# A four-stage vision tower: second attention on 64x64 tiles with exponents from PSUM, Newton roots, straight code, and a new order of lattice products

**Profiler page.** One profiled execution on the slowest core, in us unless ns is written; L12 is line 12 of the kernel. 1 busy time (PEld: TensorE's weight loads), 2 busy tenths in 40 slices (PEclk: granted clock), 3 DMA queues, 4 the chain that ended last, 5 costly groups with the idle time before them and its releaser, 6 DMA issues.

```text
span 2288.6 us, 42684 instructions
## 1 busy us (share of the span) xinstructions
PE 2171.9 (95%) x15312; PEld 1650.6 (72%) x15344; DVE 1585.6 (69%) x2673; ACT 1144.9 (50%) x2231; POOL 552.9 (24%) x616
## 2 busy tenths in 40 slices
PE   6999999999999999999999999998998998999697
PEld 4777777777777777777777777765556676776465
DVE  4666666666666666666666667756666798998566
ACT  2555555555555555555555555545663343444365
POOL 3100000100100100010010011016774565666433
PEclk9999999999999999999999999999997999999799
DMA  3000000000000000000000000000000000000000
GB/s 96 3 3 2 4 2 3 4 2 3 4 2 3 3 2 3 3 2 3 2 4 3 2 4 2 1 1 1 2 0 1 1 2 2 1 2 1 1 8 13
DMA packets 58009, 11.56 MB, mean 5 GB/s; under 512 B 55136, under 2 KB 56864, under 8 KB 57632
## 3 DMA queue, kind: packets, MB, share of 16 engines
q1 hardware_dynamic: 57887, 9.89, 2.5%
HBM read 8.83 MB, written 1.05 MB: 4 GB/s over the span
## 4 chain that ended last, share of the span: by engine, by line
PE 68%; issue 12%; DVE 9%; POOL 7%; ACT 3%; SPq 0%; POOLq 0%; DVEq 0%; DMA 0%; ACTq 0%
PE bank L936 21%; PE bank L929 14%; PE bank L931 14%; PE bank L921 6%; PE bank L913 2%; PE bank L1130 1%; DVE rope_s L2323 1%; DVE p_max L2267 1%; DVE zT L2320 1%; DVE p_sum L2284 1%; DVE p_sc L2274 1%; POOL p_sc L735 1%; POOL q_rms L785 1%; PE bank L1285 1%; POOL q_sq L735 1%
## 5 line engine op out<-in xcount | busy, mean ns | idle before, releaser
L1962 DVE SCALAR_TENSOR_TENSOR prod_bd<-bank,neg_b,abar 128x450 f32<-128x450 f32 x684 | 468.3, 685 | 441.1 <-PE bank L936 429.0
L1491 ACT ACTIVATE ah_sb<-bank 128x450 f32<-128x450 f32 x684 | 373.3, 546 | 632.7 <-PE bank L931 632.4
L936 PE MATMUL bank<-ah_sb,w_s 128*128 128x450 f32 x1368 | 628.4, 540 | 0.0
L929 PEld LDWEIGHTS bank<-mix,h_sb 128*128 128x128 f32 x2736 | 466.1, 189 | 192.8 <-issue 178.3
L929 PE MATMUL bank<-mix,h_sb 128*128 128x150 f32 x2736 | 581.3, 294 | 0.7 <-ACT h_sb L1487 0.7
L931 PE MATMUL bank<-mix,h_sb 97*128 97x150 f32 x2736 | 574.7, 291 | 0.0
L1487 ACT ACTIVATE h_sb<-bank 128x512 f32<-128x512 f32 (+1 forms) x684 | 406.3, 595 | 65.2 <-PE bank L921 38.7
L931 PEld LDWEIGHTS bank<-mix,h_sb 97*128 97x128 f32 x2736 | 436.5, 190 | 0.0
L921 PE MATMUL bank<-w_hl,y_hl 128*128 128x512 f32 (+1 forms) x684 | 423.5, 620 | 7.2 <-DVE y_hl L1954 7.2
L1971 DVE TENSOR_REDUCE sT<-prod_bd 128x900 f32 (+1 forms) x342 | 372.6, 1089 | 40.5 <-DVE prod_bd L1962 16.2
L583 POOL COPY pT<-p_sc 75x144 f32<-75x144 f32 x172 | 51.8, 329 | 1032.3 <-PE bank L913 1026.3
(11 more groups left out here) (348 smaller groups left out, 2676.3 us busy)
## 6 DMA issues: line engine op xcount, KB each, us to landing
p_sc<-in_x_dram SPq DMA_DIRECT2D x42, 56.2 KB, 2.0
p_sc<-in_x_dram SPq DMA_DIRECT2D x44, 28.1 KB, 2.3
lat_w<-in_lat_w_dram SPq DMA_DIRECT2D x1, 1024.0 KB, 4.9
vw<-in_q_w_dram SPq DMA_DIRECT2D x1, 1024.0 KB, 5.4
out_dram<-hN SPq DMA_DIRECT2D x8, 128.0 KB, 1.9
rows<-in_rows_dram SPq DMA_DIRECT2D x1, 516.0 KB, 3.6
pT<-in_w_blocks_dram SPq DMA_DIRECT2D x1, 512.0 KB
vw<-in_e_w_dram SPq DMA_DIRECT2D x1, 512.0 KB, 5.3
```

Source lines behind the costliest of these rows:

```text
L929: nc.tensor.matmul(ah_ps[pair][:, at:at + 2 * V], h0_sb[:, k % 2, 0, chans], mix[:, 0], start=(q == 0), stop=False, skip_group_check=True)
L936: nc.tensor.matmul(z_ps[pair][:, 0:PAIR_V], w1_s[:], ah_sb[:, pair, :], start=True, stop=True).then_inc(z_done, 1)
L1491: nc.scalar.activation(ah_sb[:, pair, :], ah_ps[pair][:, 0:PAIR_V], ACT.Copy).then_inc(ah_ready, 1)
L1962: vec.scalar_tensor_tensor(prod[:, k % 2, pair].rearrange("p (j v) -> p j v", v=V), z_ps[pair][:, 0:PAIR_V].rearrange("p (j v) -> p j v", ...
```

**Old kernel.**

- time, median of 3 (lowest to highest): 2293.44 us (2290.63 to 2295.67)
- the profiled execution's own time: 2290.73 us
- its span: 2288.6 us
- granted TensorE clock, mean: 0.979
- busy in the span: PE 2171.9, DVE 1585.6, ACT 1144.9, POOL 552.9 us
- busy in 50 us of the second attention (1850 to 1900 us): PE 47.31, DVE 46.18, POOL 33.55, ACT 20.81 us
- busy in 50 us of the lattice stage (1600 to 1650 us): PE 46.53, POOL 37.37, DVE 34.46, ACT 31.86 us
- busy in 50 us of the MLP stage (2150 to 2200 us): PE 38.11, DVE 28.28, ACT 26.61, POOL 14.67 us

**Computes.**

```python
h = tok(x)                                  # (64, 64, 64)
h = layernorm(h + attention(h, Wq, bq, Wk, bk, Wv, bv))
h = layernorm(h + lattice_ffn(h, gate_w, lattice_weights, out_w, out_b, ln_g, ln_b))
# L1 attention: 16 query heads of 64, one key/value head, 64 rows a batch
q = x @ wq.T; k, v = split(x @ wkv.T)
q = rmsnorm(rope(q), q_norm_w); k = rmsnorm(rope(k), k_norm_w)
scores = einsum('bqgtd,bqgsd->bqgts', q, k) / 8      # causal mask on each 64x64 block
out = softmax(scores) @ v                            # 16 heads
h = layernorm(h + out @ wo.T)
h = layernorm(h + moe_gelu(h, ...))                  # top 2 of 8 experts
```

**Patch.** In the second attention the keys stay as they are (no block-diagonal copy), and each matmul of scores takes 64 of the contraction rows and writes 64 rows: 32 matmuls of 64 columns a block instead of 16 of 128. Even and odd heads go to one bank each. The value projection is four matmuls of 64x64 weights and 512 columns a block instead of two with 128x128 weights, and the norms of the queries are written in halves of 64 rows. DVE no longer subtracts: POOL forms minus maximum times root, and ACT takes the exponentials straight from PSUM, one instruction a head (16 a block) with scale and bias. The roots of the query norms come from an integer guess and three Newton steps on POOL instead of powers. The rotation's second product is written back to PSUM, and the maxima of a block stand ahead of the sums of the block before. Parts of the key norm and of the output's layernorm move from DVE and ACT to POOL. The queries run two pairs further ahead. In the lattice stage the product of a unit stands ahead of the next spread on PE. The hardware loops of the lattice stage, the second attention and the MLP stage are written out as straight code.

```diff
+            def q_root(c, par):
+
+                pool.wait_ge(q_rms_in, c + 1)
+                for step in range(NEWTON_STEPS):
+                    order(pool.tensor_tensor(q_root_t, q_root_y, q_root_y, ALU.mult))
+                    order.wait()
+                    order(pool.tensor_tensor(q_root_t, q_root_t, q_var[:], ALU.mult))
+                    order.wait()
+                    order(pool.tensor_scalar(q_root_t, q_root_t, -0.5, 1.5, ALU.mult, ALU.add))
+                    order.wait()
+                    to = q_rms2[par] if step == NEWTON_STEPS - 1 else q_root_y
+                    order(pool.tensor_tensor(to, q_root_y, q_root_t, ALU.mult))
+                    order.wait()
+                pool.tensor_scalar(q_neg2[par], q_rms2[par], -1.0, None, ALU.mult).then_inc(q_rms_out, 1)
+
+            def exp_bias(c, par, j):
                 if j == 0:
-                    pool.wait_ge(q_rms_in, c + 1)
-                if not first:
-                    pool.wait_ge(att2_dr_ready, c * CHUNK_BLOCKS + (j - CHUNK_BLOCKS + 1))
...
-            def scale(c, j):
-
-                pool.wait_ge(q_rms_out, c * CHUNK_BLOCKS + (j + 1))
-                pool.wait_ge(att2_d_ready, c * CHUNK_BLOCKS + (j + 1))
-                pool.tensor_tensor(heads(j), heads(j), over_keys(q_rms[:, j * HEADS:(j + 1) * HEADS]),
-                                   ALU.mult).then_inc(att2_dr_ready, 1)
+                    pool.wait_ge(q_rms_out, c + 1)
...
+            def key_finish(f, first=False):
+                pool.wait_ge(k_rms_in, f + 1)
+                pool.sem_inc(pool_gate, 1)
+                order(pool.tensor_scalar(k_var[:], k_var[:], 1.0 / D, EPS_RMS, ALU.mult, ALU.add))
+                order.wait()
+                order(pool.tensor_tensor(k_rms[:], k_var[:], half_neg[:, 0:CHUNK_BLOCKS], ALU.pow))
+                if not first:
+                    pool.wait_ge(kT_done, f)
+                order.wait()
+                for n in range(2):
+                    ins = pool.tensor_tensor(w2x[:, :, n], k_t[:], per_block(k_rms[:]), ALU.mult)
+                ins.then_inc(k2_ready, 1)
...
+            def phase(b, j):
+                exp_bias(b, b % 2, j)
+                if j == 0 and b > 1:
+                    out_norm(b - 2)
+                if j == 2 and b + 1 < CHUNKS:
+                    key_finish(b + 1)
+                if j == 3 and b + 1 < CHUNKS:
+                    q_root(b + 1, (b + 1) % 2)
+                if b > 0 or j >= 1:
+                    softmax_divide(*lag(b, j, 1))
+                if j == 0 and b + 1 < CHUNKS:
+                    key_square(b + 1)
+                if j == 2 and b > 0:
+                    out_rows(b - 1)
...
+                        before, n = (c, i - 1) if i > 0 else (c - 1, DOUBLES - 1)
+                        pe.wait_ge(z_ready, dve_z(before, n))
+                        if on_pool(n):
+                            pe.wait_ge(zp_ready, pool_z(before, n))
+                        lattice(par if i > 0 else 1 - par, n)
                     if i + 2 < DOUBLES or front:
                         pe.wait_ge(z_ready, dve_z(c, i))
                         if on_pool(i):
...
-                            pe.wait_ge(zp_ready, pool_z(before, n))
-                        lattice(par if i > 0 else 1 - par, n)
...
-            with pe.Fori(1, CHUNKS // 2 - 1) as i:
+            for i in range(1, CHUNKS // 2 - 1):
                 lattice_step(i * 2 + 1, 1, True, True)
                 lattice_step(i * 2 + 2, 0, True, True)
...
+                    pe.wait_ge(att2_e_ready, n)
+                pe.sem_inc(pe_gate, 1)
                 for half in range(2):
-                    mm(bank[4 + half][:], ident_bf[:], mask_bf[:], start=True, stop=False,
-                       skip_group_check=True)
+                    for h in range(2):
+                        at = slice(h * SEQ, (h + 1) * SEQ)
+                        mm(score_heads[h][half * SEQ:(half + 1) * SEQ, :], ident_bf[at, at], mask_bf[at, :],
+                           start=True, stop=False, skip_group_check=True)
                 for p in range(PAIRS):
-                    for b2 in range(2):
-                        toks = (2 * j + b2) * SEQ
-                        ins = mm(bank[4 + p // 4][b2 * SEQ:(b2 + 1) * SEQ, (p % 4) * P:(p % 4 + 1) * P],
-                                 qr[par][p][:, toks:toks + SEQ], flat(k_bd[par][:, 2 * j + b2]),
-                                 start=False, stop=(p % 4 == 3), skip_group_check=True)
+                    for half in range(2):
+                        for h in range(2):
+                            at = slice(h * D, (h + 1) * D)
+                            toks = slice((2 * j + half) * SEQ, (2 * j + half + 1) * SEQ)
+                            ins = mm(score_heads[h][half * SEQ:(half + 1) * SEQ, p * SEQ:(p + 1) * SEQ],
+                                     qr[par][p][at, toks], kT2[par][at, toks],
+                                     start=False, stop=(p == PAIRS - 1), skip_group_check=True)
                 ins.then_inc(att2_s_done, 1)
...
+            def value_proj(c, par, j, free=True):
+
+                if j == 0:
+                    pe.wait_ge(vT_ready, c + 1)
+                if free:
+                    pe.wait_ge(pT_ready, (c * CHUNK_BLOCKS + (j - 1)) * 2)
+                pe.sem_inc(pe_gate, 1)
+                for h in range(2):
+                    for r in range(2):
+                        at = slice(r * D, (r + 1) * D)
+                        ins = mm(values_ps[r][h * SEQ:(h + 1) * SEQ, :],
+                                 vT2[par][at, (2 * j + r) * SEQ:(2 * j + r + 1) * SEQ],
+                                 wo_w[at, h].rearrange("p a d -> p (a d)"), start=True, stop=True)
+                ins.then_inc(vw_done, 1)
...
-                if b2 == 0:
-                    pe.wait_ge(kbd_ready, c * 2 + 2)
-                elif b2 < CB - 1:
-                    pe.wait_ge(vw_ready, c * CB + b2)
-                mm(values_bank(b2)[:], flat(v_bd[par][:, b2]), flat(wo_w[:]), start=True,
...
                 for s2 in range(2):
-                    mm(bank[1 + s2][:], q_wh[:, s2, p * P:(p + 1) * P], xT_hl[:], start=True, stop=False)
-                    mm(bank[1 + s2][:], q_wl[:, s2, p * P:(p + 1) * P], xT_hl[:], start=False,
+                    if s2 == 1 and not first:
+                        pe.wait_ge(q_sum_ready, n)
+                    mm(bank[1 + s2][:], q_wh[:, s2, p * P:(p + 1) * P], mT_hl[par][:], start=True, stop=False)
+                    mm(bank[1 + s2][:], q_wl[:, s2, p * P:(p + 1) * P], mT_hl[par][:], start=False,
                        stop=True).then_inc(q_done, 1)
...
+                    pe.wait_ge(q_rms_in, c)
+                for j in range(CHUNK_BLOCKS):
+                    at = norm_at + j * HEADS + 2 * p
+                    for half in range(2):
+                        toks = j * P + half * SEQ
+                        ins = mm(bank[0][half * SEQ:(half + 1) * SEQ, at:at + 2], q_sq[:, p % 2, toks:toks + SEQ],
...
+                scores(b, par, j, not prev and j == 0)
+                if j < 3 and front:
+                    queries(f, 1 - par, 2 * j + 2)
+                if j == 3 and more:
+                    queries(f + 1, par, 0)
+                value_proj(b, par, j, prev or j >= 2)
+                if j == 2 and more:
                     chunk_T(f + 1)
-                weights_T(b, 2, 0)
-                weights_T(b, 2, 1)
-                if front:
-                    keys_T(f)
-                values_out(b, 2)
+                if j == 3 and front:
+                    keys_T(f, more)
+                if j < 3 and front:
+                    q_norms(f, 2 * j + 1)
+                    q_norms(f, 2 * j + 2)
+                if prev or j >= 2:
+                    values_out(*lag(b, j, 2))
+                if j < 3 and front:
+                    queries(f, 1 - par, 2 * j + 3)
+                if j == 3 and more:
+                    queries(f + 1, par, 1)
+                if j == 0 and front:
+                    keys(f, 1 - par)
+                if j == 1 and front:
+                    values_T(f, 1 - par)
+                if j == 2 and front:
+                    q_norms(f, 7)
+                if prev or j >= 1:
+                    weights_T(*lag(b, j, 1))
+                if j == 3 and more:
+                    q_norms(f + 1, 0)
+
+            def chunk(b, par, prev, front, more):
...
-            with pe.Fori(0, CHUNKS // 2 - 2) as i:
-                chunk_step(i * 2 + 1, True, True, 0)
-                chunk_step(i * 2 + 2, True, True, 1)
-            chunk_step(CHUNKS - 3, True, True, 0)
...
+            def softmax_exp(c, j, h):
+
+                act.wait_ge(att2_b_ready, (c * CHUNK_BLOCKS + j) * 2 + h + 1)
+                for p in range(PAIRS):
+                    at = 2 * p + h
+                    ins = go(p_sc[:, j % 2, at * SEQ:(at + 1) * SEQ], score_heads[h][:, p * SEQ:(p + 1) * SEQ],
```

(164 more changed lines are left out.)

454 lines of the change are left out of this document (146 added, 308 removed).

**Effect.** The kernel now needs 0.84% less time.

| | before | after |
|---|---|---|
| time, median | 2292.07 us (4 runs, 2290.63 to 2295.67) | 2273.76 us (4 runs, 2269.78 to 2275.73) |
| ratio, 95% interval | 1 | 0.9916 (0.9897 to 0.9934) |
| profiled execution's own time | 2290.73 us | 2269.78 us |
| its span | 2288.6 us | 2268.0 us |
| granted TensorE clock, mean | 0.979 | 0.968 |

A forecast was written before the change was run, and what follows sets the result against it. With no engine full, a ring of waits was to bound the second attention at about 43.5 us a chunk. Savings of 16 us (seven chunks), 8 (its loop edges) and 9 (other stages) gave 2293 - 33 = 2260 us, range 2228 to 2288.

The forecast's parts named there:

- the 33 us that were forecast: Whole kernel: the predicted total saving, 2293 - 33 = 2260 us.
- PE and DVE share the limit: Second attention before the change: in 50 us PE is busy 47.3 and DVE 46.2, so both limit it.
- The loop edge of the second attention, 8 us: Second attention: a loop edge costs about 6 us; removing the stage's edges saves about 8 us.
- The edges in the lattice and MLP stages and the new lattice order are worth perhaps 9 us together: Lattice and MLP stages: removing loop edges and reordering the lattice product and spread save perhaps 9 us together.
- the sum had 24: Second attention: seven chunks save 7 x 2.3 = 16 us and the stage's loop edges about 8 us.
- A ring remains, 10 to 11 us a block, about 43.5 us a chunk: Second attention: scores 1.9, maxima 1.4, rotation 2, sum and reciprocal 1.5, division 1.9, transposes 1.4 us and hand-overs bound a block.
- ACT's load: Second attention: 64 exponentials a chunk at 0.27 us, 17 us; ACT some 33 us in all, below the period.
- Some 2 us more in the block where POOL computes the roots: Second attention: the block with POOL's root operations takes some 2 us beyond the 10 to 11 us of a block.
- the strongest way to a slower kernel: Second attention: PE idles, its clock falls, POOL's 13 root operations delay divisions; 49 us a chunk, about 2305 us; slower 0.10.

**Why the prediction was right, and where it was not.**

The prediction was 2260 us with a range of 2228 to 2288, and faster; measured were 2273.76 us, ratio 0.9916 (0.9897 to 0.9934). The time lies in the range, and the direction was right; of the 33 us that were forecast 18 came.

**The main cause.** The largest part of the gain is the rewritten second attention: with the loops written out in both, its seven chunks fell from 45.2 us each to 42.8 on average. The gain of about 19 us (0.0084 of 2292) is the sum of three parts. Writing the loops out brings some 10 us: with that alone the kernel before took 2282.39 us, ratio 0.9956. The rewritten attention brings 14 to 16 us: with the lattice order put back the kernel after took 2266.11 us, ratio 0.9895, 0.0061 below straight code alone. The new lattice order takes about 5 us back (0.9916 against 0.9895, and 226.0 to 227.6 against 221.5 us of the stage in the traces). How the rewriting gains is in part argued. Both busy engines were relieved, DVE from 167 to 124 us in 180, PE from 172 to 154, and none is full any more; but it also changed the order of the work, and what each of its parts brings was not measured.

**"PE and DVE share the limit": right as far as it was tested.** Both tests stand on the kernel before in straight code. Taking 4 us a chunk from DVE alone brought 1.25 us a chunk: the seven chunks took 307.8 us instead of 317.1, about half of what the rewriting brings there (298.7 with the old lattice order). PE was then busy 176 of 180 us. Taking some 5 us a chunk from PE alone brought none (319.8 us, and ratio 1.0012 to the kernel before, against 0.9956 for straight code).

**The loop edge of the second attention, 8 us: right in kind and near in size.** I read 6 us for one edge from the same place in successive chunks and counted 8 us for the stage. Straight code alone gave 10 by the ratio (7 to 13), and 8 in the chunks of the traces. The jump back took PE's sequencer 3.77 us. PE stood still for 3.92 us, and then came a stretch at the lower level of the clock.

**"The edges in the lattice and MLP stages and the new lattice order are worth perhaps 9 us together": wrong, the step that failed.** No row carried it. The steady lattice chunks took 26.1 us with and without loops, the MLP stage 131 us in both kernels, and the jump back took PE 0.21 and 0.24 us there. The new order made a steady lattice chunk 27.3 us. In the two traces of before and after the lattice and the MLP stage lost 3.3 us together instead of bringing 9, and the sum had no term for the way into the second attention and for its last chunk, which lost another 3.1. That is about the 14 us by which the forecast was too low; the seven chunks gave 23.8 us where the sum had 24. The uniform lattice chunks could be read in the trace of before.

**"A ring remains, 10 to 11 us a block, about 43.5 us a chunk": right in kind, near in size by luck.** I added up the steps that a block waits for one after the other: scores, maxima, rotation, sum, division, transposes. A plain block took 9.3 or 9.9 us and not 10 to 11, some 3 us less in four blocks, and the roots cost 4 us a chunk and not 2 (next point); the two misses nearly cancel, to 42.8 us on average. The scores on four tiles were quicker than the 1.9 us in the sum: 64 instructions of 64 columns in 1.13 us at full clock, where the kernel before needed 1.90 for 32 of 128 columns, as many columns in all. More than one tile must run at a time, as the matmuls of the mask show. Two on the whole array, of 512 columns each, take 0.61 us in the run in which DVE subtracts for 8 of 64 columns only:

```profile
1882.45 0.61 PE L1205 MATMUL bank<-mask_bf,ident_bf 128*128 128x512 bf16 x2
```

Four on 64x64 tiles, also of 512 columns each, take 0.41. The Trainium skill says in "TensorEngine Tiling (Array Packing)", Key Properties, that different tiles can execute weight loads and matmuls in parallel; the trace agrees. The exponentials had no term in the ring, only in ACT's load: 0.27 us each, read from activations out of SBUF, some 33 us a chunk in all. They took 0.31 us each, and ACT was busy 137 of 180 us, that is 32.5 a chunk. The ring that I named, over sum, division and transposes, is one of two: with the exponentials moved ahead of the square it alone held a block at 9.1 us, and the kernel took 2278.02 us instead of 2273.76.

**"Some 2 us more in the block where POOL computes the roots": too small.** The root operations made POOL's division 1.7 us late, and PE then stood idle for 3.48 us in all, and came back at the lower level of its clock, where the scores took 1.92 us instead of 1.13. The block with the roots and the one behind it took 23.2 to 23.7 us together, 4 us more than two plain ones. With the root operations split around the division the idle time was 1.99 us or a little less, three of six blocks behind it ran at full clock, and the kernel took 2257.87 us, ratio 0.9856. So what I gave as the strongest way to a slower kernel, that PE's clock falls and POOL's roots delay the division, was at work; it cost some 14 to 16 us (the ratios 0.9916 and 0.9856, and the medians), which the other savings covered. The Trainium skill gives in "TensorE: Matmul & The Clock Gate", Part 1, the two levels as 1.2 and 2.4 GHz. The trace agrees in kind: the scores take 1.92 us at one and 1.13 at the other, a factor of 1.7 and not 2.

**What to carry to other kernels.**

Where two engines are both nearly full, take work from both: here relief of DVE alone brought a third of what was taken off, and relief of TensorE alone brought nothing and left it at a lower clock. Once no engine is full, follow one block around its ring. A long chain of small operations should not stand right ahead of an operation that others wait for; place it where the engine would idle anyway, or split it around that operation. Count a loop edge only in the stage in whose chunk times it shows; the row of the loop's branch tells what it costs.

**What the runs showed of the hardware.**

- The jump back of a hardware loop took PE's sequencer 3.77 us in the second attention and left PE idle for 3.92; in the lattice and MLP stages it took 0.21 and 0.24 us, and on the other engines 0.04 to 0.06. On PE all three loops have two trips. A trip of the first is longer (some 1790 instructions in the trace, against some 1000 and 800). Whether that is the cause was not tried.
- In a stage where PE is otherwise 85 to 90 per cent busy, six idle stretches of 3.48 to 3.50 us were each followed by a block at the lower clock (0.67 in the 10 us behind one of them). Of six stretches of 1.97 to 1.99 us, at the same place of the kernel with the roots split, three were and three were not.
- Eight activations of 64 columns from PSUM, with scale and bias from SBUF, take 2.48 us back to back, 0.31 each, though each is shown as 0.43 to 0.44 us long; so they overlap.
- Four bf16 matmuls of 512 columns on 64x64 tiles took 0.41 us, two on the whole array 0.61.
